# A decoder stage on one core: both norms' rows split before they are transposed, the transposes moved from TensorE to the DMA queue

## The chip, the cores and the metric

The kernel runs on one core of one Trainium2 chip. The metric is the device time of one execution in microseconds (us); of several runs the median is taken. A run under the hardware profiler gives the trace from which all rows below come.

## The reference, cut to what matters

Input x has 16 sequences of 256 tokens with 256 features. One layer of the whole model is: a four-layer decoder with a residual and a norm behind it, a cross attention to a short context with a residual and a norm, and a mixture of 8 experts with a residual and a norm. The change is in the decoder alone, which computes

```python
for i in range(4):
    xn = layer_norm(x, ln1_w[i], ln1_b[i])          # (x - mean) * rsqrt(var + eps) * w + b, over features
    x = x + mha(xn, ...)                            # 16 heads of 16, causal mask with ALiBi slopes, then Wo
    xn = layer_norm(x, ln2_w[i], ln2_b[i])
    h = gelu(xn @ ffn1_w[i].T + ffn1_b[i])          # 256 -> 1024
    x = x + (h @ ffn2_w[i].T + ffn2_b[i])           # 1024 -> 256
```

mha begins with `qkv = xn @ Wi.T + bi`. So each normed row xn enters exactly one product, with a weight and a bias: of Wi and bi, or of ffn1_w and ffn1_b.

## The kernel before, in words

Numbers are float32. A product on TensorE is made from float16 halves: each operand is split into a high part (rounded to float16) and a low part (the rest), and three matmuls (high by high, high by low, low by high) are summed in PSUM (`split_matmuls`, line 87, whose matmuls all carry line 93). Weights are multiplied by WS = 64 when they are split, and the evictions divide by 64.

The 4096 tokens are cut into 8 groups of 512 tokens; 4 layers by 8 groups make 32 steps n. All engines run the same list of bodies, written out by hand for each engine (`all_bodies`): PRE, HEAD, SECOND, then 29 STEADY bodies, then LAST, TAIL, END. A STEADY body n (a round) works on four groups at once: `ahead` (norm, queries and keys of group n+1), `front` (attention of group n), `back` (output projection, second norm and first feed-forward product of group n-1) and `tail` (second feed-forward product of group n-2). Three bodies of each layer also bring in the next weights: swap 1 (the queries', keys' and values' weights, "qkv"), swap 2 ("o") and swap 3 ("f1" and "f2"). PRE, HEAD and SECOND are swaps 1 to 3 of the first layer.

Each engine runs its own list strictly in the order in which it is written, and waits on semaphores. The steps that matter here, by the names used in the text:

- **TensorE.** Row scores RS(c,s) (`row_scores`, lines 701 and 705) go to the only pair of PSUM banks M; VectorE takes their maxima (`maxima`, line 1235), and the next RS waits until that is done (`pe.wait_ge(mx_in.sem, mx_in.after(n, ST * c + s))`). Key scores KS(c,s) (`key_scores`, line 717) go to the only pair SC; ScalarE takes their exponential (`exps`, line 1020), and the next KS waits for that. Four RS and KS chunks c of three parts s make one group. `attend` (750, 754) sums the values; `turn_maxima` (725), `turn_outputs` (764) are small transposes; QK 0 to 3 (`queries_keys`), V (`values`), OP 0 and 1 (`attended`), H 0 to 7 (`hidden`) and Y 0 to 3 (`shrunk`) are the weight products, all on line 93. RS(n+1,0,s) are those of the next group, written into the same round.
- **The norms.** VectorE makes z, the rows less their mean and times their root, token-major (`norm1`, `norm2_scaled`, line 160). TensorE transposes z in float32 to feature-major, four 128 by 128 blocks a bank, two banks for each norm (`turn`, line 660: T1 for the first norm, T2 for the second). ScalarE evicts each bank twice, with the norm's weight and bias as the activation's scale and bias: as float32 to xT32 and as float16 to the high half of xT (`norm1`, `norm1_high`, `norm2`, `norm2_high`, lines 927 to 944 and 978 to 993). VectorE subtracts them for the low half (`low`, line 1175).
- **The attention's output** takes the other way already: ScalarE makes its high half token-major (`outputs_high`, line 975), VectorE the low half (`outputs_low`, line 1206), and SyncE issues one DMA transpose of each 128 by 1024 half (`turn_attended`, line 548). The products OP wait for them.
- **SyncE** issues all DMAs in its written order: the heads' rows (`heads_high`, `heads_low`), the maxima (`maximum`), the weights (`raw`, 12 chunks of 512 columns in 4 buffers) and small columns and rows.
- **PSUM.** Besides M, SC and O there are three banks, handed out in a fixed cyclic order (`tiles_of`); a step waits until the step three places before it was read.
- **Weights of a swap.** ScalarE makes the high half with scale 64 (`weights`, line 924), VectorE the low half (line 1149). In swap 2 `value_row` (line 734) multiplies the value bias through the output weights.

Of the kernel before, what the change touches and what calls it, by code (L numbers as in the profile page):

```python
# [10 lines left out]
ALU = mybir.AluOpType  # L11
# [339 lines left out]
def decoder(nc, sb, sem, psum, shared, dram):  # L351
# [22 lines left out]
    cols = sb("cols", [P, 20], F32)  # L374
    AHEAD_COLS = 8
    qbias = sb("qbias", [P, 2], F32)
# [7 lines left out]
    z, xT32, xT = (shared[k] for k in ("z", "xT32", "xT"))  # L384
# [10 lines left out]
    def sig(name, per, unit=1):  # L395
        return Signal(sem("d_" + name), per, unit)

    s_const, s_rows, s_x_first, s_x = sem("d_const"), sem("d_rows_in"), sem("d_x_first"), sem("d_x_in")
    s_init, s_masks = sem("d_init"), sem("d_masks")

    raw_in, w_hi, w_lo = [sig(f"raw_in{i}", NCH // NRAW, 16) for i in range(NRAW)], sig("w_hi", NCH), sig("w_lo", NCH)
    ahead_in, qb_ready, row_in, back_in = sig("ahead_in", 1, 16), sig("qb_ready", 1), \
        [sig(f"row_in{i}", 1, 16) for i in range(2)], sig("back_in", 1, 16)

    ln1_steps, z1 = sig("ln1_steps", NORM_STEPS), sig("z1", TT)
    T1_ps, xh1, xf1, xl1 = sig("T1_ps", KD), sig("xh1", KD), sig("xf1", KD), sig("xl1", KD)
# [15 lines left out]
    T2_ps, xh2, xf2, xl2 = sig("T2_ps", KD), sig("xh2", KD), sig("xf2", KD), sig("xl2", KD)  # L422
# [7 lines left out]
                       "xf1": xf1, "xh1": xh1, "xl1": xl1, "xl2": xl2, "xf2": xf2, "z1": z1, "z2": z2}  # L430
# [4 lines left out]
        "T1": [(xf1, 1), (xh1, 1)], "V": [(v_f, 1)], "QK": [(qk_f, 1), (qk_h, 1)], "MT": [(mrow_in, 1)],  # L435
        "OS": [(on_in, 1)], "OP": [(xo, 1)], "T2": [(xf2, 1), (xh2, 1)],
# [3 lines left out]
    ROUND = {"T1": 1, "QK": 1, "MT0": 1, "MT1": 1, "V": 0, "MT2": 0, "MT3": 0, "OS": -1, "OP": -1,  # L440
             "T2": -1, "H": -1, "Y": -2}
# [4 lines left out]
    def tiles_of(ahead, front, back, tail):  # L446
# [3 lines left out]
        out = f(("V", 0)) + b(("OS", 0, 1, 2, 3)) + f(("V", 1)) + a(("T1", 0))  # L450
        out += t(("Y", 0)) + a(("T1", 1)) + b(("OP", 0)) + f(("MT", 2)) + b(("OP", 1)) + a(("QK", 0, 1, 2))
        out += t(("Y", 1)) + f(("MT", 3)) + t(("Y", 2)) + b(("T2", 0, 1)) + a(("QK", 3)) + t(("Y", 3))
# [54 lines left out]

    def group(g, off):
        return (g + off) % NG if isinstance(g, int) else g + off
# [5 lines left out]
    def _(sp):  # L515
        for s in (*raw_in, ahead_in, *row_in, back_in, *heads_in, *m_in, oT_in, start.x0_in, start.ctx_in):
            sp.sem_inc(s.sem, s.credit())
        xd = dram["x"].rearrange("(n p) d -> p n d", p=P)
        sp.dma_start(x[:, 0:TT, :], xd[:, 0:TT]).then_inc(s_x_first, 16)
        sp.dma_start(ident[:, :], dram["ident"]).then_inc(s_const, 16)  # L520
# [21 lines left out]

        def turn_attended(n):
# [7 lines left out]
        def raw(l, chunks):  # L551

            for i in chunks:
# [5 lines left out]
                if i == 2 * NRAW - 1:  # L559
                    sp.wait_ge(vo_ps.sem, vo_ps.after(l))  # L560
                sp.dma_start(w_raw[i % NRAW][:, :], dram["weights"][bass.ds(l, 1), :, i * CH:(i + 1) * CH]
                             .rearrange("a p n -> (a p) n")).then_inc(raw_in[i % NRAW].sem, 16)

        def columns(l, part, done):
            sp.dma_start(cols[:, part], dram["cols"][bass.ds(l, 1), :, part].rearrange("a p c -> (a p) c"))\
              .then_inc(done.sem, 16)

        def ahead_columns(l):
            for s in (qk_f, qk_h):
                sp.wait_ge(s.sem, s.after(l * NG - 1))  # L570
                part_from_wait(sp, shared["sp_gate"])
            sp.wait_ge(qb_ready.sem, qb_ready.after(l - 1))
            part_from_wait(sp, shared["sp_gate"])
            columns(l, slice(0, AHEAD_COLS), ahead_in)

# [7 lines left out]
        def back_columns(l):  # L583
            for s in (h_f, h_h):
                sp.wait_ge(s.sem, s.after(l * NG - 1))
                part_from_wait(sp, shared["sp_gate"])
            columns(l, slice(AHEAD_COLS, 20), back_in)

        def body(kind, n, g, swap, l, ahead, front, back, tail):
            if swap == 1:  # L590
                ahead_columns(l)
                raw(l, range(NRAW))
# [9 lines left out]
            if back:  # L602
                turn_attended(n)
# [2417 lines left out]
```

## Time and profile before

| | |
|---|---|
| median of 3 runs (range) | 3442.47 us (3439.6 to 3446.05) |
| the profiled execution: its time, and its span from first to last instruction | 3439.72 us, 3438.0 us |
| decoder | 0 to about 1720 us of the span; the 29 STEADY bodies from about 152 to 1717 |
| busy share of the span | TensorE 94%, VectorE 77%, ScalarE 67%, GpSimd 48% |
| granted TensorE clock, mean | 0.976 |

A row of the timeline gives the start of a group of equal instructions, the time they took, engine, line, operation, output and inputs, shape, their number, and in brackets the idle time ahead of it with what ended it. Where consecutive rows overlap, the next instruction had begun while the last one drained; then the distance from start to start is what a step costs its engine. PE is TensorE, DVE VectorE, ACT ScalarE, POOL GpSimd, SP SyncE.

### The profile page before, as it was taken

To read this page: it belongs to the slowest core of one execution; us is meant where nothing else is said; L and a number is where in the kernel's file an instruction comes from. 1 tells how busy PE (TensorE), PEld (TensorE's weight loads), DVE (VectorE), ACT (ScalarE), POOL (GpSimd) and SP (SyncE) were. 2 spreads that over 40 slices of the span, in tenths; PEclk is the share of its full clock that TensorE was granted. 3 is DMA by queue.
4 is the path that set the end of the run, shared out by engine and by line. 5 is a ranking of instruction groups with operands and counts; after the bars stand their busy time and mean duration, and the time that the engine had idled before them with its cause. 6 is when DMAs were issued, how large, how long until landed. Compare 5 with 4: busy or idle time off the path is not lost. (4 is left out here: it accounts for less than half of the span.)

```text
span 3438.0 us, 75734 instructions
## 1 busy us (share of the span) xinstructions
PE 3216.9 (94%) x29328; PEld 2124.7 (62%) x29328; DVE 2649.5 (77%) x5209; ACT 2292.0 (67%) x3508; POOL 1651.8 (48%) x1612
## 2 busy tenths in 40 slices
PE   5899998999999999999987896999999999999998
PEld 2466665665656666566654554566666666666665
DVE  4777777777777777777676888898888888888867
ACT  3677777777777777777755675666656666666665
POOL 2354453534445454444545543664445444444475
PEclk8999999999999999999998998999999999999999
DMA  3111111111111111111112212100000000000001
GB/s 116 51 45 42 54 55 49 45 42 50 52 53 45 42 51 52 52 42 42 45 51 62 74 58 69 53 25 15 27 1 27 1 27 1 27 1 27 1 13 38
DMA packets 172067, 139.62 MB, mean 41 GB/s; under 512 B 87904, under 2 KB 159840, under 8 KB 169568
## 3 DMA queue, kind: packets, MB, share of 16 engines
q1 hardware_dynamic: 171712, 134.79, 12.8%
q8 instruction: 235, 3.85, 0.5%
q14 instruction: 120, 0.98, 0.1%
HBM read 49.35 MB, written 8.39 MB: 17 GB/s over the span
## 5 line engine op out<-in xcount | busy, mean ns | idle before, releaser
L2857 POOL TENSOR_TENSOR e_hT<-e_h,e_hT 128x512 f16<-128x512 f32 x512 | 613.9, 1201 | 600.7 <-ACT e_hT L2606 577.3
L1356 POOL TENSOR_SCALAR_AFFINE_SELECT PR<-PR 128x512 f32<-128x512 f32 (+1 forms) x384 | 308.3, 807 | 831.3 <-ACT PR L1020 828.0
L2600 ACT ACTIVATE e_h<-e_h,e_b 128x512 f32<-128x512 f32 x512 | 365.4, 714 | 415.6 <-DVE e_h L2686 415.6
L1235 DVE TENSOR_REDUCE mx<-maxima_pair 128x4 f16<-128x1024 f32 (+1 forms) x384 | 469.3, 1222 | 209.8 <-PE maxima_pair L705 209.8
L93 PE MATMUL bank<-xT,w_half 128*128 128x512 f16 x2400 | 565.6, 386 | 5.7 <-DVE xT L1175 4.2
L1020 ACT ACTIVATE PR<-scores_pair 128x1024 f32<-128x1024 f32 x384 | 391.4, 1019 | 94.1 <-PE scores_pair L717 93.7
L2544 PE MATMUL bank<-VS,e_hT 128*128 128x256 f16 x3072 | 389.0, 273 | 5.9 <-DVE VS L2649 4.6
L93 PEld LDWEIGHTS bank<-xT,w_half 128*128 128x128 f16 x2400 | 227.1, 99 | 270.7 <-issue 27.9
L2544 PE MATMUL bank<-e_w,e_hT 128*128 128x256 f16 x3072 | 388.7, 273 | 4.5 <-POOL e_hT L2857 4.3
L2544 PEld LDWEIGHTS bank<-VS,e_hT 128*128 128x128 f16 x3072 | 300.2, 98 | 112.6 <-DVE VS L2649 5.1
L2544 PEld LDWEIGHTS bank<-e_w,e_hT 128*128 128x128 f16 x3072 | 300.6, 98 | 109.7 <-POOL e_hT L2857 6.5
L93 PE MATMUL bank<-w_half,hT 128*128 128x256 f16 x3072 | 364.4, 276 | 2.2 <-DVE hT L1158 2.2
L93 PEld LDWEIGHTS bank<-w_half,hT 128*128 128x128 f16 x3072 | 297.0, 99 | 61.6 <-issue 13.3
L2606 ACT ACTIVATE e_hT<-e_h 128x512 f16<-128x512 f32 x512 | 322.5, 630 | 16.2
L2696 DVE SCALAR_TENSOR_TENSOR x<-e_b,expert_weight,x 128x256 f32<-128x256 f32 x224 | 239.4, 1118 | 0.0
L1376 POOL TENSOR_TENSOR x<-x,spare 128x256 f32<-128x256 f32 x256 | 205.2, 838 | 18.6 <-DVE z L160 18.6
L701 PE MATMUL maxima_pair<-KS,QS 63*128 63x256 f16 (+1 forms) x2048 | 152.3, 248 | 60.2 <-DVE mx L1235 51.3
L1365 POOL TENSOR_TENSOR QK<-qk,QK 128x512 f16<-128x512 f32 x128 | 149.1, 1165 | 112.9 <-ACT qk L950 103.9
L1013 ACT ACTIVATE spare<-bank,cols 128x512 f32<-128x512 f32 x256 | 172.7, 683 | 38.5 <-PE bank L93 38.1
L2686 DVE TENSOR_TENSOR e_h<-maxima_pair,e_common 128x512 f32<-128x512 f32 x192 | 131.1, 689 | 80.0 <-PE maxima_pair L2522 38.5
L2686 DVE TENSOR_TENSOR e_h<-scores_pair,e_common 128x512 f32<-128x512 f32 x192 | 132.1, 688 | 65.9 <-PE scores_pair L2522 50.7
L1004 ACT ACTIVATE hT<-bank,cols 128x512 f16<-128x512 f32 x256 | 171.8, 686 | 6.6 <-PE bank L93 2.9
(216 smaller groups left out, 6235.5 us busy)
## 6 DMA issues: line engine op xcount, KB each, us to landing
QS<-QK SPq DMA_DIRECT2D x240, 128.0 KB, 2.1
KS<-QK SPq DMA_DIRECT2D x192, 128.0 KB, 2.1
PR<-in_expert_weights SPq DMA_DIRECT2D x16, 1024.0 KB, 5.0
stage<-in_weights SPq DMA_DIRECT2D x48, 256.0 KB, 3.2
xT<-in_x SPq DMA_DIRECT2D x8, 512.0 KB, 3.8
xT_f<-xT SPq DMA_DIRECT2D x8, 512.0 KB, 3.7
stage<-xT_f SPq DMA_DIRECT2D x4, 1024.0 KB, 5.3
out<-stage SPq DMA_DIRECT2D x8, 512.0 KB, 3.3
```

The source lines that it names most:

```text
L93: last = pe.matmul(out, stat(a, k), mov(b, k), start=(k == 0 and n == 0), stop=(k == tiles - 1 and n == 2))
L1013: act.activation(h32[:, m % NH32, :], tile(kind, "H", m)[:, :], ACT.Gelu, bias=cols[:, COL["f1b"] + m:COL["f1b"] + m + 1], scale=1.0 / WS) ...
L1020: act.activation(PR[c % 2][:, s, :], SC[:, :], ACT.Exp).then_inc(p_in.sem, 1)
L1235: dve.tensor_reduce(out, src, AX.X, ALU.max, negate=True).then_inc(mx_in.sem, 1)
L1356: pool.affine_select(blocks, blocks, [[0, x], [1, P]], base=0, channel_multiplier=-1, compare_op=ALU.is_ge, fill=nothing).then_inc(past.se ...
L1376: last = pool.tensor_tensor(x[:, bass.ds(g * TT + t, 1), :], x[:, bass.ds(g * TT + t, 1), :], rows[:, row, :].unsqueeze(1), ALU.add)
L2544: last = pe.matmul(y_bank(tile), hT[r % 2][a][:, f, tile * P:(tile + 1) * P], w2[e % 2][b][:, i + f * NI, :], start=i == f == n == 0 and u ...
L2600: act.activation(h32[r % 2][:, j, :], h32[r % 2][:, j, :], ACT.Gelu, bias=b1[:, e, m:m + 1], scale=1.0 / WS)\
L2606: act.activation(hT[r % 2][0][:, f, t * GT:(t + 1) * GT], h32[r % 2][:, j, :], ACT.Copy).then_inc(h_h.sem, 1)
L2686: dve.tensor_tensor(out, bank_of(r, p), part, ALU.add).then_inc(added.sem, 1)
L2696: dve.scalar_tensor_tensor(x[:, n:n + 1, :], b2[e % 2][:, :, :], weight[:, at:at + 1], x[:, n:n + 1, :], ALU.mult, ALU.add).then_inc(bias_ ...
L2857: pool.tensor_tensor(hT[r % 2][1][:, f, part], h32[r % 2][:, j, :], hT[r % 2][0][:, f, part], ALU.subtract)\
```

## The change

The affine part of both norms leaves the rows and goes into the weights: the scale of each feature multiplies the weights' rows when they are split (on ScalarE and VectorE, the scale is now a column instead of the constant 64), and the norm's bias times the weights is added to the product's bias. For this, TensorE makes in each swap 1 and swap 3 a set of one-column float32 matmuls from the raw weights (`norm_bias`: 6 tiles by 2 for qkv, 8 by 2 for f1), and VectorE adds them to the biases (`query_bias`, `hidden_bias`). All layers' columns are loaded once at the start.

z is then split token-major, as the attention's output is: ScalarE makes the high half in one activation of 128 by 1024 (`normed_high`), VectorE the low half in one subtraction (`normed_low`), and SyncE issues a DMA transpose of each half (`turn_normed`). The transposes T1 and T2, the eight evictions and the four subtractions of a round go away. The cyclic order of the three banks is shorter by T1 and T2. The lists of all engines are rewritten around this: on TensorE QK 0 and 1 stand ahead of `turn_maxima` 2 and `attend` 0 and ahead of OP 0 and 1; on VectorE `normed_low(0)` and the swaps' weights stand between maxima(2,1) and maxima(2,2), and `normed_low(1)` between Y 2's addition and maxima(n+1,0,0).

```diff
-        out = f(("V", 0)) + b(("OS", 0, 1, 2, 3)) + f(("V", 1)) + a(("T1", 0))
-        out += t(("Y", 0)) + a(("T1", 1)) + b(("OP", 0)) + f(("MT", 2)) + b(("OP", 1)) + a(("QK", 0, 1, 2))
-        out += t(("Y", 1)) + f(("MT", 3)) + t(("Y", 2)) + b(("T2", 0, 1)) + a(("QK", 3)) + t(("Y", 3))
+        out = f(("V", 0)) + b(("OS", 0, 1, 2, 3)) + f(("V", 1)) + t(("Y", 0)) + a(("QK", 0, 1)) + f(("MT", 2))
+        out += b(("OP", 0, 1)) + a(("QK", 2)) + t(("Y", 1)) + f(("MT", 3)) + t(("Y", 2)) + a(("QK", 3)) + t(("Y", 3))
         out += b(("H", 0, 1, 2, 3)) + a(("MT", 0)) + b(("H", 4, 5, 6, 7)) + a(("MT", 1))
...
+    def scaled_parts(l, part, i):
+        if part not in ("qkv", "f1"):
+            return [(0, CH, WS)]
+        wide, col = ((3 * D, COL["ln1w"]), (F, COL["ln2w"]))[part == "f1"]
+        at, out = (i - PARTS[part].start) * CH, []
+        for k in range(KD):
+            a, b = max(k * wide - at, 0), min((k + 1) * wide - at, CH)
+            if a < b:
+                out.append((a, b, cols_ws[:, l, col + k:col + k + 1]))
+        return out
...
+        def turn_normed(i, n, users):
+            for last, m in users:
+                sp.wait_ge(last.sem, last.after(m))
+            for h, ready in enumerate((zh[i], zl[i])):
+                sp.wait_ge(ready.sem, ready.after(n))
+                sp.dma_start_transpose(xT[i][h].rearrange("p k (t n) -> p (k t) n", t=TT),
+                                       z16[i][h].rearrange("p k t n -> p (k t n)")).then_inc(zT_in[i].sem, 16)
...
+            if ahead:
+                turn_normed(0, n + 1, ((V_ps, n), (QK_ps, n)))
             if back:
                 turn_attended(n)
             if front:
...
+            if back:
+                turn_normed(1, n - 1, ((H_ps, n - 2),))
             if ahead:
...
-        def turn(kind, n, stage, k, ps, src):
...
-            last.then_inc(ps.sem, 1)
+        def norm_bias(n, l, part, wide, tiles, col, done):
+            pe.wait_ge(value_cols_in, 16 * 2)
+            pe.wait_ge(o_in.sem, o_in.after(n - 1))
+            for i in PARTS[part]:
+                pe.wait_ge(raw_in[i % NRAW].sem, raw_in[i % NRAW].after(l, i // NRAW + 1))
+            for m in range(tiles):
+                for k in range(KD):
+                    at = PARTS[part].start * CH + k * wide + m * P
+                    last = pe.matmul(O[:, m:m + 1], w_raw[at // CH % NRAW][:, at % CH:at % CH + P],
+                                     cols[:, l, col + k:col + k + 1], start=k == 0, stop=k == KD - 1)
+            last.then_inc(done.sem, 1)
...
+            if swap == 1:
+                norm_bias(n, l, "qkv", 3 * D, 6, COL["ln1b"], nb1_ps)
             if swap == 2:
                 value_row(n, l)
-            if ahead:
-                pe.wait_ge(z1.sem, z1.after(n + 1))
-                turn(kind, n, "T1", 0, T1_ps, z[0])
+            if swap == 3:
+                norm_bias(n, l, "f1", F, KF, COL["ln2b"], nb2_ps)
...
             if ahead:
-                turn(kind, n, "T1", 1, T1_ps, z[0])
-            if back:
-                if swap == 3:
-                    part_ready("o", l)
-                attended(kind, n, 0)
+                if swap == 1:
+                    part_ready("qkv", l)
+                queries_keys(kind, n, 0)
+                queries_keys(kind, n, 1)
             if front:
                 turn_maxima(kind, n, n, 2)
                 attend(n, 0, swap, l)
                 key_scores(n, 1, 1)
                 row_scores(n, 3, 1)
             if back:
+                if swap == 3:
+                    part_ready("o", l)
+                attended(kind, n, 0)
                 attended(kind, n, 1)
-            if ahead:
-                if swap == 1:
-                    part_ready("qkv", l)
-                queries_keys(kind, n, 0)
-                queries_keys(kind, n, 1)
...
-            if back:
-                pe.wait_ge(z2.sem, z2.after(n - 1))
-                turn(kind, n, "T2", 0, T2_ps, z[1])
             if ahead:
                 row_scores(n + 1, 0, 0)
             if front:
                 key_scores(n, 2, 2)
-            if back:
-                turn(kind, n, "T2", 1, T2_ps, z[1])
             if ahead:
                 queries_keys(kind, n, 3)
...
-                act.activation(w_half[0][:, i * CH:(i + 1) * CH], w_raw[i % NRAW][:, :], ACT.Copy, scale=WS)\
-                   .then_inc(w_hi.sem, 1)
-        def norm1_high(kind, n, k):
...
+                for a, b, scale in scaled_parts(l, part, i):
+                    last = act.activation(w_half[0][:, i * CH + a:i * CH + b], w_raw[i % NRAW][:, a:b], ACT.Copy,
+                                          scale=scale)
+                last.then_inc(w_hi.sem, 1)
+        def normed_high(i, n):
+            done = (z1, z2)[i]
+            act.wait_ge(done.sem, done.after(n))
+            act.wait_ge(zT_in[i].sem, zT_in[i].after(n - 1))
+            act.activation(z16[i][0], z[i].rearrange("p t (k n) -> p k t n", k=KD), ACT.Copy).then_inc(zh[i].sem, 1)
...
+            if ahead:
+                normed_high(0, n + 1)
+            if front:
                 values(kind, n, 1)
...
-            if ahead:
-                if swap == 1:
-                    act.wait_ge(ahead_in.sem, ahead_in.after(l))
-                norm1(kind, n + 1, 0)
...
-            if back:
-                if swap == 3:
-                    act.wait_ge(back_in.sem, back_in.after(l))
-                norm2_high(kind, n, 0)
             if front:
                 exps(n, 2, 2)
             if back:
-                norm2(kind, n, 0)
-                norm2(kind, n, 1)
+                normed_high(1, n - 1)
...
+        def hidden_bias(l):
+            for s in (h_f, h_h):
+                dve.wait_ge(s.sem, s.after(l * NG - 1))
+            dve.wait_ge(nb2_ps.sem, nb2_ps.after(l))
+            dve.tensor_tensor(f1bias[:, :], O[:, 0:KF], cols[:, l, COL["f1b"]:COL["f1b"] + KF], ALU.add)\
+               .then_inc(fb_ready.sem, 1)
...
-        def low(i, n, k, high, full, done):
-            dve.wait_ge(high.sem, high.after(n, k + 1))
-            dve.wait_ge(full.sem, full.after(n, k + 1))
-            dve.tensor_tensor(xT[i][1][:, k, :], xT32[i][:, k, :], xT[i][0][:, k, :], ALU.subtract)\
-               .then_inc(done.sem, 1)
+        def normed_low(i, n):
+            dve.wait_ge(zh[i].sem, zh[i].after(n))
+            dve.tensor_tensor(z16[i][1], z[i].rearrange("p t (k n) -> p k t n", k=KD), z16[i][0], ALU.subtract)\
+               .then_inc(zl[i].sem, 1)
 
...
+            if front:
+                maxima(n, 2, 1)
+            if ahead:
+                normed_low(0, n + 1)
             if swap == 1:
                 weights(l, "qkv")
-            if front:
-                maxima(n, 2, 1)
+                query_bias(l)
             if swap == 2:
                 value_row(l)
+            if swap == 3:
+                weights(l, "f1")
+                hidden_bias(l)
+            if front:
+                maxima(n, 2, 2)
             if back:
                 outputs_low(n)
-            if front:
...
-            if swap == 3:
-                weights(l, "f1")
-            if ahead:
-                low(0, n + 1, 0, xh1, xf1, xl1)
             if tail:
                 shrunk(kind, n, group(g, -2), 0)
             if front:
                 maxima(n, 3, 0)
-            if ahead:
-                low(0, n + 1, 1, xh1, xf1, xl1)
+                maxima(n, 3, 1)
             if back:
                 attended(kind, n, group(g, -1), 0)
                 attended(kind, n, group(g, -1), 1)
-            if front:
-                maxima(n, 3, 1)
...
                 shrunk(kind, n, group(g, -2), 2)
+            if back:
+                normed_low(1, n - 1)
             if ahead:
                 maxima(n + 1, 0, 0)
-            if back:
-                low(1, n - 1, 0, xh2, xf2, xl2)
-            if ahead:
                 maxima(n + 1, 0, 1)
-            if back:
-                low(1, n - 1, 1, xh2, xf2, xl2)
-            if ahead:
                 maxima(n + 1, 0, 2)
```

## Rows read from the trace of the kernel before

**Rows 1.** Busy us (instructions) of PE, PEld, DVE, ACT, POOL; clock; one plain round

```profile
1507.12:1559.46 52.34, 51.51 (x560) 33.46 (x558) 38.34 (x84) 39.35 (x58) 24.79 (x28) 1.00 0.15 42
```

**Rows 2.** Timeline of TensorE in that round

```profile
1513.78 0.60 PE L660 MATMUL bank<-ident,z 128*128 128x128 f32 x4
1514.31 0.40 PE L717 MATMUL scores_pair<-QS,KS 64*128 64x128 f16 x8
...
1515.09 2.79 PE L93 MATMUL bank<-w_half,hT 128*128 128x256 f16 x24
...
1518.63 0.66 PE L660 MATMUL bank<-ident,z 128*128 128x128 f32 x4
1519.77 1.48 PE L93 MATMUL bank<-w_half,oT 128*128 128x256 f16 x12 [0.48 <-DMA oT<-OTs]
...
1536.86 0.60 PE L660 MATMUL bank<-ident,z 128*128 128x128 f32 x4
1537.39 0.39 PE L701 MATMUL maxima_pair<-KS,QS 63*128 63x256 f16 x4
...
1537.73 0.39 PE L717 MATMUL scores_pair<-QS,KS 64*128 64x128 f16 x8
1538.05 0.66 PE L660 MATMUL bank<-ident,z 128*128 128x128 f32 x4
1538.54 1.46 PE L93 MATMUL bank<-xT,w_half 128*128 128x512 f16 x6
1539.93 0.39 PE L717 MATMUL scores_pair<-QS,KS 64*128 64x256 f16 x4
1540.16 0.38 PE L701 MATMUL maxima_pair<-KS,QS 63*128 63x256 f16 x4
```

**Rows 3.** Timeline of VectorE there

```profile
1500.34 1.23 DVE L1235 TENSOR_REDUCE mx<-maxima_pair 128x8 f16<-128x1024 f32 x1 [2.02 <-PE maxima_pair L705]
...
1513.16 1.22 DVE L1235 TENSOR_REDUCE mx<-maxima_pair 128x4 f16<-128x1024 f32 x1
1515.56 1.22 DVE L1206 TENSOR_TENSOR OTs<-On,OTs 128x1024 f16<-128x1024 f32 x1 [1.18 <-ACT OTs L975]
1516.70 1.22 DVE L1235 TENSOR_REDUCE mx<-maxima_pair 128x8 f16<-128x1024 f32 x1
```

**Rows 4.** Timeline of ScalarE there

```profile
1514.47 1.05 ACT L975 ACTIVATE OTs<-On 128x1024 f16<-128x1024 f32 x1
...
1538.17 1.01 ACT L1020 ACTIVATE PR<-scores_pair 128x1024 f32<-128x1024 f32 x1
```

**Rows 5.** Groups by line: busy us, mean ns, idle before

```profile
L1175 DVE TENSOR_TENSOR xT<-xT 128x512 f16<-128x512 f32 x64 | 51.8, 809 | 29.9 <-ACT xT L933 29.9
...
L933 ACT ACTIVATE xT<-bank,cols 128x512 f16<-128x512 f32 x64 | 50.0, 781 | 0.0
```

**Rows 6.** The DMA transposes of oT, summed over the run

```profile
L548 SPq DMA_TRANSPOSE oT<-OTs x64: 1232/1294/2240, 101.4 to 1776.9; - x64
...
DMA to landing us min/median/max: 2.7/2.8/3.6
```

**Rows 7.** DMA issues by form: count, size, median us to landing

```profile
x<-in_x SPq DMA_DIRECT2D x1, 3584.0 KB, 15.6
```

**Rows 8.** Timeline of TensorE in a swap 1 round

```profile
424.63 0.40 PE L701 MATMUL maxima_pair<-KS,QS 63*128 63x128 f16 x8 [3.51 <-DVE mx L1235]
...
425.18 4.46 PE L93 MATMUL bank<-w_half,hT 128*128 128x256 f16 x24
```

**Rows 9.** Timeline of TensorE in a swap 3 round

```profile
535.78 0.39 PE L701 MATMUL maxima_pair<-KS,QS 63*128 63x256 f16 x4 [2.17 <-DVE mx L1235]
```

**Rows 10.** Timeline of TensorE, value row of a swap 2 round

```profile
1347.12 1.03 PE L734 MATMUL bank<-stage,value_cols 128*128 128x256 f32 x4
```

**Rows 11.** ScalarE: table loads opening a swap 3 round and the next

```profile
523.64 1.28 ACT L1020 ACT_TABLE_LOAD   x1
...
585.14 1.28 ACT L1020 ACT_TABLE_LOAD   x1
```

## What the trace lets one expect

> **What bounds the kernel now.** I read the page's busy shares first, then the busy time of one round by stretches, then each engine's timeline over that round, the groups by line, the DMA queue, and at last the rounds in which weights change. A plain round is the unit: 52.34 us, of which TensorE is busy 51.5 at a granted clock of 1.00, that is 2.4 GHz, while VectorE and ScalarE are busy 38 and 39 [rows 1]. The reader should see two things there. TensorE sets the pace, so work taken from it pays at once, one round of 29 after the other. And the other two engines, though a quarter idle, are tied to it by single buffers: TensorE may not start row scores RS before VectorE has read the ones before out of the only M pair, nor key scores KS before ScalarE has read SC. An engine with time to spare can still come late to such a hand-over, and what stands ahead of the hand-over in its list decides that.
>
> **What goes.** T1 and T2 are four blocks of four transposes. Start to start they cost TensorE 0.53 (1513.78 to 1514.31), 1.14 with the wait of 0.48 for the attention's DMA transposes behind it (1518.63 to 1519.77), 0.53 (1536.86 to 1537.39) and 0.49 (1538.05 to 1538.54) [rows 2]. That is 2.69 a round. The 0.48 belongs to it, because OP now stands behind QK 0 and 1, which give its transposes some 2.7 us more (two products like the QK 3 that takes 1.39 from start to start) [rows 2]. ScalarE loses eight evictions of 0.78 and gains two activations of the form that takes 1.05; VectorE loses four subtractions of 0.81 and gains two of 1.22 [rows 3 to 5]. That is 4.1 and 0.8 us less a round on engines which have idle time anyway; I count it at nothing.
>
> **What comes, step by step in a plain round.**
>
> *RS(2,2).* VectorE works without a break from 1500.34, where TensorE released it, to the end of maxima(2,1) at 1514.38 [rows 3]. RS(2,2) needs that end. It comes behind KS(0,2), which with T1 gone starts at 1513.78 instead of 1514.31 and takes about a quarter of a us [rows 2], so TensorE would arrive at 1514.0. Wait 0.4: most of what the first T1 block gives is taken back. Bounds: 0 and the block's 0.53.
>
> *QK 0.* normed_low(0) follows maxima(2,1) and ends near 1515.5 (1.22, as its twin L1206). SyncE then issues the second transpose, which has the form of oT's: 1.3 to issue, 2.8 to land, at worst 3.6 [rows 6]. It lands near 1518.4. TensorE reaches QK 0 where T1's second block began, 1518.63, less 0.1 to 0.3. I take a wait of 0.05; bounds 0 and 0.9. Behind these transposes SyncE's list holds the attention's; they have the two QKs, a maximum's transpose and `attend` 0 as cover.
>
> *RS(n+1,0,1): the step that decides.* VectorE's list now has normed_low(1) ahead of maxima(n+1,0,0). normed_low(1) waits for ScalarE's normed_high(1), and that stands behind exps(2,2), which waits for KS(2,2). So the only M pair is held through a chain over three engines. From the start of KS(2,2): 0.44 to the start of its exponential (1537.73 to 1538.17), 1.01 for it, 1.05 for normed_high, 0.04 to hand over, 1.22 for normed_low, 1.22 for maxima, 0.05 to TensorE, less 0.16 because two instructions of one engine overlap by 0.08 (L1206 begins at 1515.56 for 1.22, the next starts at 1516.70): 4.87 [rows 2 to 4]. In that time TensorE has KS(2,2) itself 0.32, QK 3 1.39 and KS(3,0) 0.23, together 1.94 [rows 2]; then comes RS(n+1,0,1). Wait 2.93. Before, maxima(n+1,0,0) stood first and TensorE found it done. Bounds: 0 if the chain were hidden after all, and 3.3 if GpSimd's work slows VectorE there. I take the worked 2.93, since each link has a row of its own form. Behind the stalled VectorE wait maxima(n+1,0,1) and (0,2); they have Y 3 (2.79 in its form [rows 2]) in between. H 0's transposes start as maxima(n+1,0,0) does and are covered by the same Y 3.
>
> *Sum:* 0.4 + 0.05 + 2.93 - 2.69 = 0.7 us more a round, and 30 rounds have it (29 and SECOND): 21.
>
> **The rounds that change weights.** In swap 1, RS(2,2) waited 3.51 us for VectorE, held by the weights, and the product behind ran at half the clock, 4.46 instead of 2.79 [rows 2, 8]. Now the weights stand behind maxima(2,1), so this goes, with its clock: 3.51 + 1.67 less the 0.5 that T1 hid, 4.7. In its place come 12 one-column float32 matmuls. The trace has none of one column. A float32 product shows as two instructions (two products of the value row as four in 1.03, 0.26 each [rows 10]); transposes go at 0.13 each. I take 0.13, as one column is nearer to the smaller shape: 24 times 0.13 is 3.1, less the 0.4 wait that it hides, 2.7. Gain 2.0, three times: 6. Bounds for the price 0, if it all lies beside VectorE's own work, and 6.2. Swap 3 was 61.50 us long, 9.2 over a plain round [rows 1, 11]; its first wait, 2.17 [rows 9], and about 1 us of followers go, and 32 instructions, 4.2 less 0.4, come: 0.6 more, three times 2 (bounds -9 and +13). Its second wait, for f2's weights, stays. In swap 2 the value row hides the 0.4: three times, 1. Together 5 less.
>
> **Start and end.** In PRE the first transposes stand on SyncE's queue behind the load of the rest of x, 3584 KB and 15.6 us [rows 7]; the first QK did not need that queue. I take 4 us as an estimate, about a quarter of the load; bounds 0 and 8. LAST and TAIL lose T2 and have no next RS: 1 less.
>
> **The sum** is 21 - 5 + 4 - 1 = 19 on the profiled execution's 3439.72, 3459. That execution is 2.75 below the median of the runs shown, so the forecast is 3462 us, 0.6% slower. With the bounds of QK 0, of the chain's links and of the one-column matmuls this case reaches from 3440 to 3490.
>
> A page of the Trainium skill speaks against the change at its root: "VectorE: DVE Perf Modes", sections "The three transpose paths" and "Rules for kernel authors", puts a 128 by 128 transpose at 390 ns on TensorE and 1309 ns by DMA and advises TensorE where PSUM will do as destination. Estimate from that page: 16 blocks for one norm at 1.309 us are 20.9 us, which from V's end near 1513.8 would bring QK 0 to 1534.7, 16 us late in each round. The rows of oT do not bear it out: eight blocks land in 2.8 [rows 6].
>
> **The rivals.**
>
> *The removed work pays in full (faster).* If VectorE's wait at normed_low(1) did not reach TensorE, a round would gain 2.69 - 0.45 = 2.24, 30 rounds 67, and with the other parts (-2) the time would be 3373. For it: TensorE is busy 51.5 of 52.34 [rows 1] and all else has idle time. Against it: the written order, which gives VectorE no way past normed_low(1). The point of decision is the length of that wait: the change breaks even when it falls from 2.93 to 2.3. Chance 0.20.
>
> *The clock falls in the new wait (slower still).* After 3.51 us of idle the product that followed ran at half the clock [rows 8]; after 2.17 the row scores kept their short time, 0.39 [rows 9]. The new idle time, about 2.8, lies between. If the clock fell, Y 3 behind it would cost 1.67 more, 30 times 50: 3512. Chance 0.18, nearer to the row without a fall.
>
> *Swap rounds and links repay (no change).* If the one-column matmuls lie wholly beside VectorE's weights and the chain is 0.3 shorter, 14 to 25 us go: about 3440. Chance 0.08.
>
> *The transposes come late (slower).* If each took its worst row, 2.24 to issue and 3.6 to land [rows 6], the second would land at 1513.9 + 2.24 + 3.6 = 1519.7 and QK 0 would wait 1.3 in each round, 29 times 1.25 more than the likeliest case: 3498. For it: SyncE issues four more of them a round. Against: 2.8 is the median of 64. Chance 0.02. By the page's rate, named above, it would be 16 us a round, about 3930.
>
> **Chances.** Likeliest case 0.52. A measurement of this kernel tells about 0.2%, 7 us, from no change. Faster: the first rival and a little of the third, 0.23. Within 0.2% (3436 to 3449): the rest of the third and the lower edge of the likeliest, 0.14. Slower 0.63. The range from 3395 to 3512 leaves out the first rival, 2 in 10.
>
> **What would show it.** In the profile after: no L660; two activations and two subtractions of 1.05 and 1.22 a round; before RS(n+1,0,1), between KS(3,0) and Y 3, TensorE idle for 2.5 to 3 us with maxima named as releaser; RS(2,2) late by 0.4; QK 0 with a wait below 0.5; rounds of 53.0; swap 1 rounds near 56; granted clock 1.00 in plain rounds. The prediction is wrong if RS(n+1,0,1) follows KS(3,0) without that gap, if the clock falls there, or if QK 0 waits for more than 1 us.

## The result, and the profile after

The changed kernel takes 3513.69 us (median of four runs, 3510.75 to 3514.21) against 3443.04 for the kernel before, measured beside it: a ratio of 1.0205, 95% interval 1.0192 to 1.0219. It is 2.05% slower, some 71 us. The direction was forecast, and so was the wait that causes the larger part of it; but the forecast was 3462, and the time lies just above the range's upper end of 3512.

The profiled execution has a span of 3511.6 us. The first view is three plain rounds by stretches, from one opening table load of ScalarE to the next (columns: from and to, length, then the busy time of TensorE, its weight loads, VectorE, ScalarE and GpSimd, the granted clock, DMA share, GB/s).

```profile
152.94:206.46 53.52, 49.82 (x541) 31.58 (x541) 37.63 (x81) 35.98 (x51) 24.99 (x28) 1.00 0.24 61
261.26:316.21 54.95, 51.24 (x541) 32.25 (x541) 37.84 (x82) 35.99 (x51) 24.98 (x28) 0.97 0.24 60
316.21:372.65 56.44, 52.73 (x541) 32.90 (x541) 37.90 (x82) 36.00 (x52) 25.10 (x28) 0.94 0.23 58
```

The plain round of before was 52.34, with TensorE busy 51.51 of it and the clock at 1.00 [rows 1]. Now there are three kinds. In the first, TensorE has 1.7 us less to do, and yet the round is 1.2 longer: TensorE waits. In the other two TensorE's busy time is up again by 1.4 and 2.9 with the same instructions, and the granted clock is down. The 29 STEADY rounds took 53.99 us on average before and take 56.34.

Where it waits, and what follows, is in TensorE's timeline. Here is the end of KS(3,0), the step that decides and Y 3, in the rounds of the second and third row, and in one where the clock stayed.

```profile
291.55 0.39 PE L732 MATMUL scores_pair<-QS,KS 64*128 64x256 f16 x4
294.71 0.61 PE L716 MATMUL maxima_pair<-KS,QS 63*128 63x256 f16 x4 [2.77 <-DVE mx L1221]
...
295.46 3.90 PE L93 MATMUL bank<-w_half,hT 128*128 128x256 f16 x24
...
349.73 0.61 PE L716 MATMUL maxima_pair<-KS,QS 63*128 63x256 f16 x4 [2.77 <-DVE mx L1221]
...
350.48 5.30 PE L93 MATMUL bank<-w_half,hT 128*128 128x256 f16 x24
...
1545.24 0.39 PE L716 MATMUL maxima_pair<-KS,QS 63*128 63x256 f16 x4 [2.77 <-DVE mx L1221]
...
1545.68 2.79 PE L93 MATMUL bank<-w_half,hT 128*128 128x256 f16 x24
```

Before, RS(n+1,0,1) came 0.23 us behind the start of KS(3,0) [rows 2]; now it comes 3.16 behind it, with TensorE idle for 2.77. That idle time is in all 29 rounds. In 23 of them Y 3 takes from 3.8 to 5.30 us instead of 2.79, and often the row scores take 0.61 instead of 0.39: 5.30 for 2.79 and 0.61 for 0.39 are the lower level of the clock, 1.2 instead of 2.4 GHz. The stretch from the row scores to the end of Y 3 says so in its granted clock (the column with 0.50 and 1.00), in a round with the long Y 3 and in one with the short:

```profile
349.73:355.78 6.05, 6.05 (x34) 3.95 (x36) 1.23 (x1) 0.00 (x0) 5.86 (x9) 0.50 0.25 50
186.39:189.60 3.21, 3.21 (x34) 2.62 (x36) 1.23 (x1) 0.00 (x0) 3.21 (x6) 1.00 0.47 94
```

VectorE and ScalarE show the chain that makes the wait (ScalarE first).

```profile
290.25 1.02 ACT L1001 ACTIVATE PR<-scores_pair 128x1024 f32<-128x1024 f32 x1 [2.02 <-PE scores_pair L732]
291.17 1.05 ACT L942 ACTIVATE xT<-z 128x1024 f16<-128x1024 f32 x1
```

```profile
289.59 0.42 DVE L1187 SCALAR_TENSOR_TENSOR x<-bank,x 128x256 f32<-128x256 f32 x1 [0.16 <-PE bank L93]
292.25 1.26 DVE L1161 TENSOR_TENSOR xT<-z,xT 128x1024 f16<-128x1024 f32 x1 [2.24 <-ACT xT L942]
293.44 1.21 DVE L1221 TENSOR_REDUCE mx<-maxima_pair 128x4 f16<-128x1024 f32 x1
```

VectorE stands idle for 2.24 us at normed_low(1), which waits for normed_high(1), which waits its turn behind exps(2,2). The maxima that TensorE needs could have been taken from 290.0 on, when VectorE had nothing else to do; they are taken at 293.44.

A second, smaller wait is at QK 0 (the early part of the same round; the rows also show RS(2,2) behind KS(0,2)), and the transposes' own line says why (issue in ns, minimum, median, maximum; then landing in us).

```profile
267.25 0.40 PE L732 MATMUL scores_pair<-QS,KS 64*128 64x128 f16 x8
267.81 0.40 PE L716 MATMUL maxima_pair<-KS,QS 63*128 63x128 f16 x8 [0.16 <-DVE mx L1221]
...
272.34 2.75 PE L93 MATMUL bank<-xT,w_half 128*128 128x512 f16 x12 [0.53 <-DMA xT<-xT]
```

```profile
L565 SPq DMA_TRANSPOSE xT<-xT x128: 1231/1258/3717, 15.8 to 1858.1; - x128
...
DMA to landing us min/median/max: 3.1/3.3/8.8
```

The attention's transposes landed after 2.8 [rows 6]; these land after 3.3, while in the same run the attention's land after 2.9. TensorE's waits over the 29 rounds and LAST, summed (total, times, longest):

```profile
PE maxima_pair L716 <- DVE mx L1221: 92.3, 52, 2.9
PE bank L93 <- DMA xT<-xT: 16.7, 23, 1.8
```

The changed weights' rounds: the bias matmuls in a swap 1 round with Y 0 behind them, and swap 3's second wait.

```profile
434.32 2.74 PE L675 MATMUL bank<-cols,stage 128*128 128x1 f32 x24
...
437.77 4.42 PE L93 MATMUL bank<-w_half,hT 128*128 128x256 f16 x24
...
593.03 0.39 PE L716 MATMUL maxima_pair<-KS,QS 63*128 63x256 f16 x4 [2.92 <-DVE mx L1221]
```

The wait of 3.51 ahead of Y 0 [rows 8] is gone, but here Y 0 still takes what it took behind it; in the other two swap 1 rounds it takes 2.79 and 4.03. Swap 3's second wait was 4.42 before.

### The profile page after: what moved, and what is told of

The parts are those of the page before. It is cut to its first block and busy times, and to the rows that moved or that the text cites. A ratio compares the mean times of both kernels' runs of the same rounds, so it can differ in the third digit from the quotient of the medians.

```text
span 3511.6 us, 74738 instructions
## 1 busy us (share of the span) xinstructions
PE 3225.9 (92%) x29040; PEld 2112.3 (60%) x29040; DVE 2625.7 (75%) x5162; ACT 2188.5 (62%) x3320; POOL 1648.9 (47%) x1612
## 5 line engine op out<-in xcount | busy, mean ns | idle before, releaser
L93 PE MATMUL bank<-w_half,hT 128*128 128x256 f16 x3072 | 402.4, 294 | 2.2 <-DVE hT L1132 2.2
L93 PEld LDWEIGHTS bank<-w_half,hT 128*128 128x128 f16 x3072 | 315.7, 105 | 81.8 <-issue 16.8
L994 ACT ACTIVATE spare<-bank,f1bias 128x512 f32<-128x512 f32 x256 | 172.6, 683 | 34.6 <-PE bank L93 34.2
L1351 POOL TENSOR_TENSOR hT<-spare,hT 128x512 f16<-128x512 f32 x128 | 146.9, 1156 | 75.2 <-ACT hT L985 65.3
```

The source lines that it names most:

```text
L93: last = pe.matmul(out, stat(a, k), mov(b, k), start=(k == 0 and n == 0), stop=(k == tiles - 1 and n == 2))
```

## The experiments

Each time below stands beside runs of the kernel before on the same chip, and the ratio is to these. Differences between experiments are taken from the ratios, times 3443 us; by their intervals each is good to some 6 us.

**VectorE's order alone.** In VectorE's list, two calls change places.

```diff
+            if ahead:
+                maxima(n + 1, 0, 0)
             if back:
                 normed_low(1, n - 1)
             if ahead:
-                maxima(n + 1, 0, 0)
                 maxima(n + 1, 0, 1)
```

> The changed kernel with two calls of VectorE exchanged: the maxima of RS(n+1,0,0) run ahead of the second norm's low half instead of behind it; all else stays. Theory: the loss is the wait of RS(n+1,0,1) (2.77 us in each of 29 rounds, 80 us) and the clock that falls in it (Y 3 and the row scores behind the wait, some 42 us over the 29 rounds). Both go, and the time is about 3391 us, with a plain round of 50.7. Rival: the clock falls for another reason (the DMA transposes beside TensorE's work, or a lighter round), so that only the 80 us come back: 3433. Second rival: the loss only moves, since the transposes for H 0 are now issued later and H 0 waits: above 3450.

Measured: 3397.19 us, ratio 0.9864 (0.9849 to 0.988). In TensorE's timeline of this run:

```profile
285.15 0.39 PE L732 MATMUL scores_pair<-QS,KS 64*128 64x256 f16 x4
285.38 0.38 PE L716 MATMUL maxima_pair<-KS,QS 63*128 63x256 f16 x4
...
285.81 2.79 PE L93 MATMUL bank<-w_half,hT 128*128 128x256 f16 x24
```

The row scores follow KS(3,0) again after 0.23, and Y 3 runs at full clock. One exchanged pair is worth 117 us and turns a kernel that is 2.05% slower into one that is 1.36% faster. That is more than 29 times 2.77, so something beside the wait went with it.

**The wait kept, but filled.** TensorE does Y 3's products once more where it stood idle.

```diff
             if ahead:
+                if tail:
+                    shrunk_twice(kind, n, 3)
                 row_scores(n + 1, 0, 1)
             if tail:
                 shrunk(kind, n, 3)
```

> The changed kernel with its wait left as it is, but TensorE runs Y 3's 24 matmuls once more ahead of RS(n+1,0,1), where it stood idle for 2.77 us (Y 3 proper overwrites that result, so the output is the same). Theory, the idle stretch is what lets the clock fall: Y 3 behind the wait takes 2.79 us in every round, the wait's length itself stays, and the time is about 3472 us (42 less than the changed kernel). Rival, the clock falls for a reason other than TensorE standing idle there: Y 3 proper still takes 3.8 to 5.3 us in most rounds and the time stays at 3510 to 3520.

Measured: 3470.39 us, ratio 1.0074 (1.0062 to 1.0087).

```profile
292.02 0.39 PE L732 MATMUL scores_pair<-QS,KS 64*128 64x256 f16 x4
292.34 2.79 PE L93 MATMUL bank<-w_half,hT 128*128 128x256 f16 x24
295.18 0.39 PE L716 MATMUL maxima_pair<-KS,QS 63*128 63x256 f16 x4
...
295.62 2.79 PE L93 MATMUL bank<-w_half,hT 128*128 128x256 f16 x24
```

RS(n+1,0,1) comes as late as before, 3.16 behind KS(3,0), but nothing behind it is slow, and 24 more matmuls a round make the kernel 45 us faster. This splits the loss: 45 us are the clock (1.0205 to 1.0074), 72 the wait itself (1.0074 to 0.9864). The 72 are less than 29 times 2.77, 80, because in the three swap 3 rounds the later wait for VectorE grows from 2.92 to 4.77 when the first is gone.

**Y 3 ahead of the waiting row scores.**

```diff
             if ahead:
+                if tail:
+                    shrunk(kind, n, 3)
                 row_scores(n + 1, 0, 1)
-            if tail:
+            if tail and not ahead:
                 shrunk(kind, n, 3)
```

> The changed kernel with Y 3 moved ahead of RS(n+1,0,1) on TensorE; VectorE's order is left as it is. Theory: Y 3's 2.79 us stand where TensorE was idle for 2.77, so that wait and the fall of the clock in it go; but Y 3 no longer covers the maxima between RS(n+1,0,1) and RS(n+1,0,2), and RS(n+1,0,2) waits some 0.95 us in its place. Time 3514 - 29 x 1.8 - 42 = about 3420 us. Rival: Y 3 was not cover, and the wait shows again in full at the next row scores: 3470 or above. Second rival, the loss does not depend on what TensorE does there: 3514.

Measured: 3434.44 us, ratio 0.9969 (0.9955 to 0.9983).

```profile
1052.60 2.79 PE L93 MATMUL bank<-w_half,hT 128*128 128x256 f16 x24
1055.43 0.39 PE L716 MATMUL maxima_pair<-KS,QS 63*128 63x256 f16 x4
...
1057.27 0.40 PE L716 MATMUL maxima_pair<-KS,QS 63*128 63x128 f16 x8 [1.11 <-DVE mx L1223]
```

The first wait is hidden and its successor is there as expected, 1.11 instead of 0.95. The time is 14 us above the one expected; 5 of these are the successor's, the rest was not followed up. TensorE's order can hide most of the wait; VectorE's order removes it.

**The same wait in the kernel before.** No part of the change is in this one.

```diff
-            if ahead:
-                maxima(n + 1, 0, 0)
             if back:
                 low(1, n - 1, 0, xh2, xf2, xl2)
             if ahead:
+                maxima(n + 1, 0, 0)
                 maxima(n + 1, 0, 1)
```

> The kernel before with one pair of VectorE's calls exchanged: the maxima of RS(n+1,0,0) behind the first low half of the second norm instead of ahead of it. No DMA transpose, no bias matmul and no split row is in it. By its round's rows, the low half ends at 1540.8 and the maxima at 1542.0, so RS(n+1,0,1), now at 1540.16, waits some 1.85 us. Theory, such a wait costs its length in every round: 3443 + 29 x 1.85 = about 3497 us if the clock stays up behind 1.85 us of idling, and up to 40 us more (3537) if it falls as it does behind 2.77 us. Rival, the old order has slack at this place: about 3443.

Measured: 3499.82 us, ratio 1.0151 (1.0132 to 1.0171).

```profile
1026.61 0.39 PE L701 MATMUL maxima_pair<-KS,QS 63*128 63x256 f16 x4 [1.80 <-DVE mx L1235]
1027.05 2.79 PE L93 MATMUL bank<-w_half,hT 128*128 128x256 f16 x24
...
1083.89 0.39 PE L701 MATMUL maxima_pair<-KS,QS 63*128 63x256 f16 x4 [1.76 <-DVE mx L1235]
...
1084.32 4.46 PE L93 MATMUL bank<-w_half,hT 128*128 128x256 f16 x24
```

The old order had no slack here. A wait of 1.76 to 1.81 costs its length in each round, and behind it Y 3 falls to 4.46 in 5 rounds: 29 times 1.76 and 5 times 1.67 are 59 us, the upper end of what the interval allows (45 to 59, with 52 measured). DMA transposes are not needed for either.

**Shorter waits in the changed kernel.** normed_high(1) goes ahead of exps(2,2) on ScalarE, and VectorE gets one more operation whose length sets the wait.

```diff
             if front:
-                exps(n, 2, 2)
+                pass
             if back:
                 normed_high(1, n - 1)
             if front:
+                exps(n, 2, 2)
                 exps(n, 3, 0)
...
                 normed_low(1, n - 1)
+                dve.tensor_tensor(late[...], z[1][...], ..., ALU.subtract)
```

> The changed kernel with the wait made shorter by a measured amount: ScalarE makes the second norm's high half ahead of exps(2,2), and VectorE does one more tensor-tensor of 128x1024 (1.2 us, into a tile that nobody reads) between the low half and the maxima. RS(n+1,0,1) then waits some 1.7 us instead of 2.77. Theory A, the clock falls only behind the longer idle: Y 3 at 2.79 us, time 3391 + 29 x 1.7 = about 3440. Theory B, any idle of that kind lets it fall: 42 us more, about 3482. In between if it falls in some rounds.

Measured: 3518.66 us, ratio 1.0212 (1.0198 to 1.0226). It told nothing of a half wait, because the added operation took 2.14 us and not 1.2: the wait is 2.77 once more, and Y 3 is slow behind it in 20 of 29 rounds. It does show that a wait of that length costs the same when something else makes it. With an operation of half the size:

> As the run with the half wait, with an added VectorE tensor-tensor of half the size (128x512 into a tile nobody reads), since the one of 128x1024 took 2.14 us and made the wait 2.77 again. RS(n+1,0,1) then waits some 1.2 to 1.6 us. Theory A, the clock falls only behind the longer idle: Y 3 at 2.79 us, time 3397 + 29 x 1.4 = about 3438. Theory B, any idle there lets it fall: 40 us more, about 3478.

Measured: 3483.99 us, ratio 1.011 (1.0092 to 1.0127). The added operation took 0.69 us in some rounds and 1.61 in others, so one run has two lengths of wait:

```profile
1016.41 0.39 PE L717 MATMUL maxima_pair<-KS,QS 63*128 63x256 f16 x4 [2.23 <-DVE mx L1223]
...
1016.85 4.46 PE L93 MATMUL bank<-w_half,hT 128*128 128x256 f16 x24
...
1075.44 0.39 PE L717 MATMUL maxima_pair<-KS,QS 63*128 63x256 f16 x4 [1.30 <-DVE mx L1223]
1075.88 2.79 PE L93 MATMUL bank<-w_half,hT 128*128 128x256 f16 x24
```

Neither theory holds: behind the longer of the two waits the clock falls in some rounds and not in others. The STEADY rounds of five runs, counted from the timelines:

| TensorE idle before RS(n+1,0,1) | Y 3 slow behind it |
|---|---|
| 1.30 us (short wait) | 0 of 7 rounds |
| 1.76 to 1.81 us (kernel before, late maxima) | 5 of 28 |
| 2.23 to 2.25 us (short wait) | 15 of 22 |
| 2.77 us (the changed kernel) | 23 of 29 |
| 2.77 us (half wait) | 20 of 29 |
| 2.77 us (QK 0 and QK 1 later, next experiment) | 24 of 29 |

The late maxima's 29th round had a wait of 2.46 and kept its clock. The fall is rare behind 1.8 us and less, and common from 2.23 on; that its share grows further between 2.25 (15 of 22) and 2.77 (67 of 87) these counts don't show.

**QK 0 and QK 1 behind attend 0.** The cyclic order of the banks changes with it.

```diff
+            if front:
+                turn_maxima(kind, n, n, 2)
+                attend(n, 0, swap, l)
             if ahead:
                 ...
                 queries_keys(kind, n, 0)
                 queries_keys(kind, n, 1)
             if front:
-                turn_maxima(kind, n, n, 2)
-                attend(n, 0, swap, l)
                 key_scores(n, 1, 1)
```

> The changed kernel with QK 0 and QK 1 moved behind the turned maxima and attend 0 on TensorE (2.3 us later), all else as it is. QK 0 waits for the DMA transposes of xT in 23 rounds, 16.7 us together. Theory: those waits were on the path and attend 0 covers them now: about 3497 us. Rival one: the wait of RS(n+1,0,1) hangs on KS(2,2), which moves with TensorE, so nothing is swallowed and the gain is the full 17; rival two: the heads are sent 2.3 us later, so RS(n+1,0,0) waits for their landing, and the time stays at 3510 or grows.

Measured: 3500.99 us, ratio 1.0162 (1.0148 to 1.0176), 15 us less than the changed kernel. TensorE's waits in the same stretch as above:

```profile
PE maxima_pair L716 <- DVE mx L1222: 92.4, 52, 2.9
...
PE bank L93 <- DMA xT<-xT: 1.3, 1, 1.3
```

16.7 us of waits became 1.3, and the wait of the row scores did not change. The transposes' delay was on the path.

**Three repairs together.** VectorE's order, QK 0 and 1 behind attend 0, and in PRE the load of x's other rows behind the first transposes.

> Three repairs of the changed kernel together: the maxima of RS(n+1,0,0) ahead of the second norm's low half, QK 0 and QK 1 behind attend 0, and at the start the load of x's other rows behind the first DMA transposes instead of ahead of them. Theory: the gains add: 3397 (the first alone) - 13 to 18 (QK 0's waits) - 3 to 5 (the start, where QK 0 waits 4.27 us for the first transposes) = 3374 to 3381 us. Rival, with the row scores no longer waiting, the heads that are sent later become the next wait, and the second repair gives nothing or costs: 3390 to 3410.

Measured: 3372.18 us, ratio 0.9788 (0.9773 to 0.9804), the fastest of the complete kernels. A plain round:

```profile
1548.97:1598.95 49.98, 49.58 (x541) 31.63 (x540) 37.77 (x82) 35.79 (x51) 24.83 (x28) 1.00 0.26 65
```

TensorE is busy for all but 0.4 us of it. By the profiles the 29 STEADY rounds are 20.9 us shorter than with VectorE's order alone, where QK 0 waited 17.7 in all. The third repair gave next to nothing: QK 0 no longer waits 4.27 us in PRE, but the load of x is now issued between the transposes and the heads, TensorE waits 8.13 for the heads instead of 4.88, and the first row scores start at 35.42 instead of 35.70.

```profile
21.46 5.83 PE L93 MATMUL bank<-xT,w_half 128*128 128x512 f16 x18 [0.24 <-DMA xT<-xT]
35.42 0.61 PE L718 MATMUL maxima_pair<-KS,QS 63*128 63x256 f16 x4 [8.13 <-DMA KS<-QK]
```

**The bias matmuls left out** (of the kernel with the three repairs). A float32 matmul shows as two instructions; 4 of 24 and 4 of 32 instructions stay, and the norms' biases are missing from the projections' biases.

```diff
-            for m in range(tiles):
+            for m in range(1):
...
-            dve.tensor_tensor(qkbias[:, :], O[:, 0:4], cols[:, l, 0:4], ALU.add)
+            dve.tensor_copy(qkbias[:, :], cols[:, l, 0:4])
...
```

> The kernel of the three repairs with the one-column matmuls of both norms' biases cut to 2 of 24 and 2 of 32; the biases' part of the projections' biases is left out of the computation. They take 2.74 us in three rounds of swap 1 and 3.63 in three of swap 3, and Y 0 behind them is at 4.3 to 4.46 us instead of 2.79 in four of those six. Theory: they are on the path with their full time, 17.7 us, and the clock's fall behind them, 6.7 us: 3372 - 24 = about 3348 us. Rival: they stand where TensorE would wait for VectorE's maxima behind the weights' low halves anyway (in the kernel before RS(2,2) waits 3.51 us there and Y 0 behind it takes 4.46): 3365 to 3372.

Measured: 3367.33 us, ratio 0.978 (0.9763 to 0.9797), by the ratios 3 us less than with them, which is within the intervals, and not 24. In a swap 1 round:

```profile
410.90 2.79 PE L93 MATMUL bank<-w_half,hT 128*128 128x256 f16 x24
415.07 0.39 PE L718 MATMUL maxima_pair<-KS,QS 63*128 63x256 f16 x4 [1.38 <-DVE mx L1224]
```

Without them Y 0 is at full clock in all six rounds, but RS(3,0) waits 1.38 in swap 1 and 1.64 in swap 3 for VectorE, which the weights hold. The profiles of the two kernels tell more than the totals. In the two rounds in which Y 0 kept its clock behind them, the whole round is 0.7 to 0.8 us longer with the bias matmuls; in the four in which it did not, 1.6 to 2.8; the rounds of swap 2, which have none, agree to 0.01. So the rival is right about the matmuls, most of whose time lies where TensorE would wait, and the clock behind them is the larger part of the some 11 us that they cost there; in the totals, scatter outside the STEADY rounds hides some of it.

## Why the prediction was right or wrong

*What goes, and RS(2,2): right.* The removed work less the wait at RS(2,2) was put at 2.69 - 0.4 = 2.29 a round. With the two waits repaired the round is 49.98 instead of 52.34, 2.36 less. RS(2,2) comes 0.56 behind the start of KS(0,2) (267.25 to 267.81), 0.3 more than without a wait, and TensorE's waits for the attention's transposes went from 12.0 to 0.3 us over the STEADY rounds, as forecast. That the whole kernel then takes 3372, where the first rival, which left the step's wait out, had 3373, is partly luck: the start and the swap rounds did not go as that sum has them.

*The step that decides: right in place, chain and length.* 2.93 was worked out; RS(n+1,0,1) is 2.93 later behind KS(3,0) than before (3.16 less 0.23). Exchanging two calls removes it, and making it in the kernel before costs its length there too.

*"The clock falls in the new wait": this is the step that failed.* The sum has no term for it, and plain rounds were to keep 1.00. It was weighed as a rival at 0.18, "nearer to the row without a fall": the two rows, 3.51 with a fall [rows 8] and 2.17 without [rows 9], were read as two sides of a threshold with 2.8 nearer to the lower one. Behind 2.23 to 2.25 the clock falls in 15 rounds of 22, behind 2.77 in 23 of 29. The trace of before had more to say. Its three waits of 3.51 and its three of about 4.42 were all followed by a fall. Behind its three waits of 2.17 the row scores kept 0.39, but in one round the product a little further on, behind one more wait, ran slow, 2.63 where the other two took 1.47:

```profile
969.82 0.39 PE L701 MATMUL maxima_pair<-KS,QS 63*128 63x256 f16 x4 [2.17 <-DVE mx L1235]
...
971.80 2.63 PE L93 MATMUL bank<-w_half,oT 128*128 128x256 f16 x12 [0.66 <-DVE w_half L1149]
```

The price is 45 us by the filled wait, against the 50 that the rival named for a fall in every round. The rival's 3512 is close to the measured time, in part by luck, since it lacks what QK 0 cost; its chance was the mistake.

*QK 0: mis-sized.* The term was 0.05 a round, with bounds of 0 and 0.9. The usual wait is about 0.5, five are over 1, and by the experiment they cost 15 us. The transposes' form was priced with oT's landing of 2.8, but these land after 3.3. The Trainium skill's price for such a transpose ("VectorE: DVE Perf Modes", "The three transpose paths", 1309 ns for 128 by 128) is not borne out as a price for each of eight blocks; the trace lands eight in 3.3.

*The rounds that change weights: half right.* The bias matmuls cost 0.11 each, not 0.13 (2.74 for 24, 3.63 for 32). That "its clock" would come back with swap 1's wait was wrong in two of the three rounds: Y 0 took 4.42, 2.79 and 4.03 behind the bias matmuls. And swap 3 was forecast longer; where the clock did not fall behind the step's wait (the filled run), its three rounds are 60.72, 62.26 and 60.75, a mean of 1.0 less than before. For the bias matmuls themselves the bound of 0 was the nearer one: 0.7 to 0.8 a round where the clock stayed, by the last experiment, against 2.7 and 3.8.

*Start: the delay is there, but most of it is taken up.* Forecast 4 us. QK 0 does wait 4.27 for its transposes, and the first row scores start 5.3 later than before (35.70 against 30.39). But the first table load of a steady round comes only 1.4 later (152.94 against 151.58): in SECOND TensorE's wait for VectorE is 1.98 instead of 4.31, and the product behind it takes 2.76 instead of 4.45.

*The sum.* 19 forecast, plus 45 for the clock and some 13 more for QK 0, is 77; the changed kernel is 71 slower. The 6 left over are of the size by which start and swap 3 came out better, which is not shown to be their cause: what follows LAST's table load, nearly all of it behind the decoder and untouched by the change, took from 1718.4 to 1727.3 us in the eleven profiled runs of this study, so a few us of any such sum are not the change's.

## What to carry to other kernels

When an instruction with a far-away input is put into an engine's list, look at what stands behind it there: a hand-over that was ready waits with it, and one exchanged pair can be worth more than the work the change removes. When such a wait makes TensorE idle, price the product behind it at the lower clock too; one row with a fall and one without are two draws, not a threshold, so count every such wait in the trace. An idle stretch that can't be removed can be filled with TensorE work, be it useless: here that won back 45 us.

## What the runs showed of the hardware

The clock's fall is a matter of chance in what a reader of the trace can see: the same idle time, in the same place of the same program, is followed by full speed in some rounds and by 1.2 GHz in others. What decides between two such rounds stays open. And idling is not the only way down: in the kernel with the three repairs TensorE runs 24 or 32 one-column matmul instructions without a gap ahead of Y 0 in six rounds, and in four of these Y 0 takes 4.33 to 4.46 us; with 4 of them left it takes 2.79 in all six.

VectorE and GpSimd delay each other. In the short-wait run the same VectorE operation takes 0.69 or about 1.6 us. GpSimd's selection, and then VectorE's operation, in the same two rounds:

```profile
1013.58 1.09 POOL L1339 TENSOR_SCALAR_AFFINE_SELECT PR<-PR 128x1024 f32<-128x1024 f32 x1 [2.39 <-ACT PR L1002]
...
1073.55 1.65 POOL L1339 TENSOR_SCALAR_AFFINE_SELECT PR<-PR 128x1024 f32<-128x1024 f32 x1 [2.40 <-ACT PR L1002]
```

```profile
1013.60 1.61 DVE L1284 TENSOR_TENSOR late<-z 128x512 f16<-128x512 f32 x1
...
1073.57 0.69 DVE L1284 TENSOR_TENSOR late<-z 128x512 f16<-128x512 f32 x1
```

They begin 0.02 us apart in both rounds. In the first VectorE's is 0.92 longer and GpSimd's is short, in the second it is the other way round, and so it is in all 29 STEADY rounds, 22 of the first kind and 7 of the second. That fits one of the two waiting for the other; which goes first, and why, stays open. The Trainium skill says as much ("Trainium Architecture — The Big Picture", "What this means for kernel authors": an exclusive lock on the port the two share, no split of its bandwidth), and these rows fit it.
